# A fused two-layer kernel: copies of the attention's output sums two units later, turned maxima copied by ScalarE, scaled sums written by GpSimd

## The chip, the cores and the metric

One core of a Trainium2 chip runs the whole program. The metric is the device time of one execution in microseconds (us), as a median of several runs. Engines are named as in the profile: PE is TensorE (matmuls; PEld its weight loads), DVE is VectorE, ACT is ScalarE, POOL is GpSimd, SP is the engine that issues the DMAs.

## The reference, cut to what matters

Two layers over 2048 rows of 128 values: a recurrent memory with an expert FFN, then an encoder block with 16 attention heads and a ternary FFN. The change lies in the attention of the second layer. Its heads are cut out of the projections by a plain reshape, so that one tile of 128 rows gives one head of 2048 queries and keys with 8 values each:

```python
qm = q.reshape(d_batch * NB_HEADS, q_len, d_head)   # 16 heads, 2048, 8
km = k.reshape(d_batch * NB_HEADS, q_len, d_head)
vm = v.reshape(d_batch * NB_HEADS, q_len, d_head)
att = jnp.einsum('nqd,nkd->nqk', qm, km)
att = jax.nn.softmax(att, axis=-1)
...
att_out = jnp.einsum('nqk,nkd->nqd', att + batch_pos, vm)
```

The part with `batch_pos` is computed elsewhere in the kernel.

## The kernel before

Three phases follow each other: memory and FFN, attention, output. Only the attention phase is touched. It takes head after head in a loop of NTURN = 4 turns with HPT = 4 heads written out in each (index j). A head has NS = 32 steps (index s) with two score units each (u = 0 to 63).

**TensorE.** In each step it issues, in this order: a search (`ma`), the main and the rest part of two score units (`st`), and a second search (`mb`). A search is a 128x512 block of plain scores for a later head, of which only the maximum of each query is wanted. The score units write transposed scores (keys by queries) with the maximum already taken off, into four banks of PSUM. In every second step four value products (`av`, L1650) follow, which add the product of values and exponentials of four units into the bank OB. At s = 21 (`TURN`) the negated maxima of the next head are turned by a transpose (`mT`, L1591), and at s = 18 and s = 2 (`OUT`) the sums of a half of the queries, already copied to SBUF, are turned (`oT`, L1613); the ones at s = 2 are those of the second half of the head before.

**VectorE.** It reduces each search to a maximum (L1726), in order. In between: the negated maxima `nmx` at s = 19 (L1729), the copy of the turned maxima `nmT` at s = 21 (L1732), and for each half of the output the sums over four partial blocks at `OUT` (L1738), the reciprocal one step later (L1743), and the product of both, written to `att`, one more step later (L1747).

**ScalarE.** It takes the exponential of each unit (L1708), four units to a group, and twice a head it copies the bank OB to SBUF (`oc`, L1696): after unit 33 for the first half, and after unit 1 of the next head for the second (`FETCH`). The copy waits for the last value product of its half; the first value product of the next half waits for the copy, since they share the bank.

**GpSimd.** For each head it places the values (`vh`, L1823) and splits the turned maxima into three bf16 parts (L1797 to L1806), which SP then sends into the rows of the queries.

**Banks.** Searches, `mT` and `oT` take three banks of PSUM in turn, in the order of the names that `slots_of` lists. Whoever takes a bank waits for the reader of the name three places before it. As the four heads of a turn are written out, the count of names in a turn must be a multiple of three. Names that begin with `skip` stand for no instruction: the bank is passed over, and the next taker waits for the reader six places before it. Here each head has two of them behind `mT`, so that the next name, the first search of step 22, takes the bank of `mT`:

```python
names += [f"mT{j}", f"skip{j}a", f"skip{j}b"] if s == TURN else []
```

All engines wait on counters of steps (`Steps`): `now(name, m)` is the count after that name in turn m, `before` the same in the turn before.

Of the kernel before, what the change touches and what calls it, by code (L numbers as in the profile page):

```python
# [1437 lines left out]
def attention_phase(nc, ctx, sb, sem, ps, c, keep):  # L1438
# [11 lines left out]
    LAST = NS - 1 - AHEAD  # L1450
    TURN = LAST + 2
    RING = 4
    FETCH = (NU // 2 + 1, 1)
    OUT = (NS // 2 + 2, 2)
    NTURN = NT // HPT
    qb, kb, qs, ks, qk_loaded = keep["qb"], keep["kb"], keep["qs"], keep["ks"], keep["qk_loaded"]
    prob = sb("prob", [P, RING, QUAD, 512], F32)
# [18 lines left out]
    def slots_of(j):  # L1476

        names = []
        for s in SR:
            names += [f"ma{j}.{s}", f"mb{j}.{s}"]  # L1480
            names += [f"mT{j}", f"skip{j}a", f"skip{j}b"] if s == TURN else []
            names += [f"oT{j}{half}" for half in range(2) if s == OUT[half]]
        return names

# [29 lines left out]
    def dve_names(j):  # L1514
        names = []
        for s in SR:
            names += [f"ma{j}.{s}", f"mb{j}.{s}"]
            names += [f"nmx{j}"] if s == LAST else []
            names += [f"nmT{j}"] if s == TURN else []
            for half in range(2):  # L1520
                names += [f"{n}{j}{half}" for k, n in enumerate(("sum", "rec", "o")) if s == OUT[half] + k]
        return names

    def act_names(j):
        names = []
        for u in UR:
            names.append(f"e{j}.{u}")
            names += [f"oc{j}{half}" for half in range(2) if u == FETCH[half]]
        return names

    pe_s = Steps(sem("pe_b"), sum((pe_names(j) for j in JR), []))
    dve_s = Steps(sem("dve_b"), sum((dve_names(j) for j in JR), []))
    act_s = Steps(sem("act_b"), sum((act_names(j) for j in JR), []))
    pool_s = Steps(sem("pool_b"), sum(([f"vh{j}"] + [f"m{k}{j}" for k in range(4)] for j in JR), []))
    first = dict(pe=sem("first_pe"), dve=sem("first_dve"), pool=sem("first_pool"))
    last = dict(pe=sem("last_pe"), dve=sem("last_dve"), act=sem("last_act"))

# [40 lines left out]
    def _(pe):  # L1578
# [51 lines left out]

        with pe.Fori(0, NTURN) as m:
            for j in JR:
                def slot_free(name):

                    k = slot_names.index(name) - MR
                    if slot_names[k][:4] == "skip":
                        k -= MR
                    pe.wait_ge(dve_s.sem, (dve_s.now if k >= 0 else dve_s.before)(freed_by(slot_names[k]), m))

                def values(v):  # L1640

                    half = v // HV
                    if v % HV == 0:

                        pe.wait_ge(act_s.sem, act_s.now(f"oc{j}{1-half}", m))
                    if v == 0:
                        pe.wait_ge(pool_s.sem, at(pool_s, "vh", m, j))
                    for n in range(QUAD):
                        kt = (QUAD * v + n) % (NU // 2) // 2
                        ins = mm(ps[32 * n:32 * n + VW, OB, :], vh[:, j, kt, :], prob[:, v % RING, n, :],  # L1650
                                 start=(v % HV == 0), stop=(v % HV == HV - 1))
                    ins.then_inc(*pe_s.ends(f"av{j}.{v}"))

                for s in SR:
                    h, t = item(j, s)
                    if t == 0:

                        pe.wait_ge(qk_loaded[h % HPT], m * HEAD_LOADS + HEAD_LOADS * (1 + h // HPT))
                    slot_free(f"ma{j}.{s}")
                    search(h % HPT, t, 0, slot(f"ma{j}.{s}")).then_inc(*pe_s.ends(f"ma{j}.{s}"))  # L1660
                    (h0, u0), (h1, u1) = [((j + n // NU) % HPT, n % NU) for n in (2 * s + ER, 2 * s + ER + 1)]
                    if u0 == 0:

                        hold(pe, held, max_loaded[(j + 1) % HPT], m * 32 + 32 * (1 + (j + 1) // HPT))
                    hb, ub = score_slot_before(h0, u0)
                    pe.wait_ge(act_s.sem, act_s.now(f"e{hb}.{ub}", m))
                    scores_main(h0, u0)
                    hb, ub = score_slot_before(h1, u1)
                    pe.wait_ge(act_s.sem, act_s.now(f"e{hb}.{ub}", m))
                    scores_main(h1, u1)  # L1670
                    scores_rest(h0, u0).then_inc(*pe_s.ends(f"st{j}.{2*s+ER}"))
                    scores_rest(h1, u1).then_inc(*pe_s.ends(f"st{j}.{2*s+ER+1}"))
                    slot_free(f"mb{j}.{s}")
                    search(h % HPT, t, 1, slot(f"mb{j}.{s}")).then_inc(*pe_s.ends(f"mb{j}.{s}"))
                    if s % 2:

                        values(s // 2)
                    if s == TURN:
                        slot_free(f"mT{j}")
                        pe.wait_ge(dve_s.sem, dve_s.now(f"nmx{j}", m))  # L1680
                        turn_maxima(slot(f"mT{j}")).then_inc(*pe_s.ends(f"mT{j}"))
                    for half in range(2):
                        if s == OUT[half]:
                            slot_free(f"oT{j}{half}")
                            pe.wait_ge(act_s.sem, act_s.now(f"oc{j}{half}", m))
                            turn_output(half, slot(f"oT{j}{half}")).then_inc(*pe_s.ends(f"oT{j}{half}"))
# [6 lines left out]
    def _(act):  # L1693
        def fetch_output(half):

            return nc.scalar.copy(oq[:, half, :], ps[:, OB, :])  # L1696

        act.sem_inc(act_s.sem, act_s.credit())
        with act.Fori(0, NTURN) as m:
            for j in JR:  # L1700
                for u in UR:
# [7 lines left out]
                    for half in range(2):  # L1709
                        if u == FETCH[half]:  # L1710

                            act.wait_ge(pe_s.sem, at(pe_s, "av", m, j, HV - 1 if half == 0 else -1, NV))
                            fetch_output(half).then_inc(*act_s.ends(f"oc{j}{half}"))

        act.wait_ge(pe_s.sem, pe_s.now(f"av{HPT-1}.{NV-1}", NTURN - 1))
        fetch_output(1).then_inc(last["act"], 1)
# [2 lines left out]
    def _(dve):  # L1719
# [22 lines left out]

            return v.reciprocal(rec[:, half, :], osum[:, half, :, DH])  # L1743

        def output(half, head):

            return v.tensor_tensor(keep["att"][:, bass.ds(head * NC + (NC + half * HT), HT), :], osum[:, half, :, 0:DH],  # L1747
                                   rec[:, half, :].unsqueeze(2).broadcast_to((P, HT, DH)), ALU.mult)
# [10 lines left out]
        with dve.Fori(0, NTURN) as m:  # L1759
            for j in JR:  # L1760
                for s in SR:
# [4 lines left out]
                    if s == LAST:  # L1766
                        dve.wait_ge(dve_s.sem, dve_s.now(f"mb{j}.{s}", m))
                        minus_largest(j + 1, QB).then_inc(*dve_s.ends(f"nmx{j}"))
                    if s == TURN:
                        dve.wait_ge(pe_s.sem, pe_s.now(f"mT{j}", m))  # L1770

                        dve.wait_ge(pool_s.sem, at(pool_s, "m1", m, j - 1))
                        copy_turned(slot(f"mT{j}")).then_inc(*dve_s.ends(f"nmT{j}"))
                    for half in range(2):
                        if s == OUT[half]:
                            dve.wait_ge(pe_s.sem, pe_s.now(f"oT{j}{half}", m))
                            sums(half, slot(f"oT{j}{half}")).then_inc(*dve_s.ends(f"sum{j}{half}"))
                        if s == OUT[half] + 1:
                            dve.wait_ge(dve_s.sem, dve_s.now(f"sum{j}{half}", m))
                            inverse(half).then_inc(*dve_s.ends(f"rec{j}{half}"))  # L1780
                        if s == OUT[half] + 2:
                            dve.wait_ge(dve_s.sem, dve_s.now(f"rec{j}{half}", m))
                            output(half, m * HPT + (j - half)).then_inc(*dve_s.ends(f"o{j}{half}"))

        dve.wait_ge(last["pe"], 1)
        sums(1, SB).then_inc(last["dve"], 1)
        dve.wait_ge(last["dve"], 1)
        inverse(1).then_inc(last["dve"], 1)
        dve.wait_ge(last["dve"], 2)
        output(1, NT - 1).then_inc(last["dve"], 1)  # L1790

    @block.gpsimd
    def _(pool):
# [10 lines left out]

        def third_part():
            return p_.tensor_tensor(nms[:, 2, :], nmr[:], nms[:, 1, :], ALU.subtract)  # L1806

        split = (first_part, first_rest, second_part, third_part)
        p_.memset(vh[:], 0.0).then_inc(held, 1)
# [9 lines left out]
        with pool.Fori(0, NTURN) as m:  # L1819
            for j in JR:  # L1820

                hold(pool, held, pe_s.sem, pe_s.before(f"av{j}.{NV-1}", m))
                p_.tensor_copy(vh[:, j, :, 0:DH], keep["v"][:, bass.ds(m * (HPT * NC) + j * NC, NC), :]).then_inc(*pool_s.ends(f"vh{j}"))  # L1823

                hold(pool, held, max_loaded[j], m * 32 + 32)
                hold(pool, held, dve_s.sem, dve_s.now(f"nmT{j}", m))
                for k in range(4):
                    if k:
                        hold(pool, held, pool_s.sem, pool_s.now(f"m{k-1}{j}", m))
                    split[k]().then_inc(*pool_s.ends(f"m{k}{j}"))  # L1830
    for s in (pe_s, dve_s, act_s, pool_s):
        assert s.next == len(s.names)

# [255 lines left out]
```

## Time and profile before

| | us |
|---|---|
| median of 3 runs | 1295.43 |
| lowest, highest | 1292.44, 1296.65 |
| the profiled execution | 1297.69 |
| its span, first to last instruction | 1295.9 |
| TensorE, VectorE, ScalarE, GpSimd busy | 1127.3, 968.2, 714.0, 146.4 |
| mean granted clock of TensorE | 0.922 of full speed |

The span lies 1.8 us below the time of its own execution, and that execution 2.3 us above the median. Busy times are sums over phases with different limits; the attention is read from its own rows.

### The profile page before, as it was taken

The numbers are of one execution on the slowest core, as the hardware profiler recorded it, in microseconds if no ns is written. First come the engines' busy times: TensorE is split into PE (matmuls) and PEld (weight loads), VectorE is DVE, ScalarE is ACT, GpSimd is POOL, SyncE is SP. The second block draws the span as 40 slices with busy tenths as digits, with TensorE's granted clock in tenths as the row PEclk, the third lists the DMA queues.
The fourth block names the chain that finished last, engine by engine and source line by source line (L and its number), as shares of the span: only waits on it lengthen the run. The fifth ranks groups of instructions, "written<-read, shape, count | busy, mean of one in ns | idle before, by whom it ended". The sixth has DMA issues, their size and how long they took to land. (4 is left out here: it accounts for less than half of the span.)

```text
span 1295.9 us, 26288 instructions
## 1 busy us (share of the span) xinstructions
PE 1127.3 (87%) x7841; PEld 566.0 (44%) x7841; DVE 968.2 (75%) x1859; ACT 714.0 (55%) x1338; POOL 146.4 (11%) x254
## 2 busy tenths in 40 slices
PE   4899998997857678999998999989999989999843
PEld 2787887886625451333332333323333323333232
DVE  3634554646476646999997999979999979999855
ACT  1434343442212213777776777867877767787600
POOL 2231221411101101000000000000000000000042
PEclk9999998998667865999998999999999989999966
DMA  4030104040350624234223224411432321343201
GB/s 125 2 106 1 35 1 75 2 54 6 68 93 1 104 13 53 20 38 39 20 22 39 25 22 33 40 25 17 39 29 21 30 40 16 26 38 31 43 5 32
DMA packets 189167, 46.28 MB, mean 36 GB/s; under 512 B 172374, under 2 KB 185846, under 8 KB 189028
## 3 DMA queue, kind: packets, MB, share of 16 engines
q1 hardware_dynamic: 189028, 44.53, 26.9%
q8 instruction: 75, 1.23, 0.4%
q14 instruction: 64, 0.52, 0.2%
HBM read 37.45 MB, written 7.05 MB: 34 GB/s over the span
## 5 line engine op out<-in xcount | busy, mean ns | idle before, releaser
L1726 DVE TENSOR_REDUCE mxp<-ps 128x1 f32<-128x512 f32 x1048 | 657.7, 683 | 61.3 <-PE ps L1587 56.8
L1708 ACT ACTIVATE prob<-ps 128x512 f32<-128x512 f32 x1024 | 532.4, 605 | 125.2 <-PE ps L1608 125.2
L1650 PE MATMUL ps<-prob,vh 128*32 128x512 f32 x2048 | 276.2, 612 | 0.0
L1587 PE MATMUL ps<-kb,qb 64*128 64x512 bf16 x524 | 204.7, 391 | 16.6 <-DVE nmT L1732 8.4
L1602 PE MATMUL ps<-qs,ks 64*128 64x512 bf16 x514 | 199.3, 388 | 14.1 <-ACT prob L1708 14.1
L1587 PE MATMUL ps<-ks,qs 64*128 64x512 bf16 x524 | 204.4, 390 | 0.4 <-DVE mxp L1726 0.4
L1601 PE MATMUL ps<-qb,kb 64*128 64x512 bf16 x514 | 196.3, 382 | 2.9
L1608 PE MATMUL ps<-qb,kb 33*128 33x512 bf16 x514 | 197.4, 384 | 0.0
L1607 PE MATMUL ps<-qs,ks 33*128 33x512 bf16 x514 | 196.9, 383 | 0.0
L1587 PEld LDWEIGHTS ps<-kb,qb 64*128 64x128 bf16 x524 | 48.8, 93 | 267.4 <-DVE mxp L1726 208.7
L1194 ACT COPY lv<-ps 128x512 f32<-128x512 f32 (+1 forms) x96 | 52.7, 551 | 75.0 <-PE ps L601 74.6
L1797 POOL CAST nms<-nmT 16x128 bf16<-16x128 f32 x17 | 4.8, 284 | 675.0 <-DVE nmT L1732 675.0
L937 DVE TENSOR_TENSOR xs<-ps,xs 128x512 f32<-128x512 f32 x48 | 32.9, 685 | 62.2 <-PE ps L601 62.2
L1607 PEld LDWEIGHTS ps<-qs,ks 33*128 33x128 bf16 x514 | 48.5, 94 | 50.6 <-issue 1.1
L1089 DVE TENSOR_REDUCE mxp<-ps 128x1 f32<-128x1024 f32 x32 | 39.1, 1223 | 41.9 <-PE ps L785 41.9
L1587 PEld LDWEIGHTS ps<-ks,qs 64*128 64x128 bf16 x524 | 49.8, 95 | 46.8 <-DVE mxp L1726 44.0
L1650 PEld LDWEIGHTS ps<-prob,vh 128*32 128x32 f32 x2048 | 40.4, 108 | 64.9 <-issue 59.1
L1602 PEld LDWEIGHTS ps<-qs,ks 64*128 64x128 bf16 x514 | 47.7, 93 | 30.6 <-ACT prob L1708 30.3
L601 PE MATMUL ps<-xs,lv 128*128 128x128 f32 x384 | 59.5, 282 | 1.3 <-DVE xs L937 1.3
L1601 PEld LDWEIGHTS ps<-qb,kb 64*128 64x128 bf16 x514 | 48.5, 94 | 22.5 <-ACT prob L1708 14.2
L601 PEld LDWEIGHTS ps<-xs,lv 128*128 128x128 f32 x384 | 51.6, 198 | 2.6 <-DVE xs L937 1.5
L589 PE MATMUL ps<-lv 128*128 128x128 f32 x320 | 50.5, 280 | 0.0
(277 smaller groups left out, 1348.0 us busy)
## 6 DMA issues: line engine op xcount, KB each, us to landing
qb<-qk_parts SPq DMA_DIRECT2D x162, 32.0 KB
kb<-qk_parts SPq DMA_DIRECT2D x162, 32.0 KB
qs<-qk_parts SPq DMA_DIRECT2D x162, 32.0 KB
ks<-qk_parts SPq DMA_DIRECT2D x162, 32.0 KB
toeplitz<-rel_table SPq DMA_DIRECT2D x16, 320.0 KB, 5.2
qk_parts<-qkparts SPq DMA_DIRECT2D x16, 192.0 KB, 3.0
w1e<-in_ffn_w SPq DMA_DIRECT2D x8, 176.0 KB, 2.8
w3e<-in_ffn_w SPq DMA_DIRECT2D x8, 176.0 KB, 2.9
```

The lines of the kernel that those rows point to most:

```text
L589: mm(out[:, s * P:(s + 1) * P], NTr[s], N[s], start=True, stop=True)
L601: ins = mm(half(SOL, i)[:, s * P:(s + 1) * P], N[s], xin, start=True, stop=True)
L1089: v.tensor_reduce(keep["mxp"][:, 0, f, pair:pair + 1], PEAK.rearrange("p a t -> p (a t)"), AX.X, ALU.max).then_inc(*dve_m.ends(f"pk{n}"))
L1194: nc.scalar.copy(lv[:, i % 2, (k + 1) % 2, 0:width].rearrange("p a t -> p (a t)"), POWER[i % 2][:, 0:width * P]).then_inc(*act_m.ends(f"lv ...
L1587: return mm(ps[:, bank, :], queries[buf][rows, f * P:(f + 1) * P], keys[buf][rows, k0:k0 + 512], start=True, stop=True)
L1601: return mm(out, kb[j][0:TWIN, keys], qb[j][0:TWIN, queries], start=True, stop=False)
L1602: return mm(out, ks[j][TWIN:P, keys], qs[j][TWIN:P, queries], start=True, stop=False)
L1607: return mm(out, ks[j][0:PR - TWIN, keys], qs[j][0:PR - TWIN, queries], start=False, stop=True)
L1608: return mm(out, kb[j][TWIN:PR, keys], qb[j][TWIN:PR, queries], start=False, stop=True)
L1650: ins = mm(ps[32 * n:32 * n + VW, OB, :], vh[:, j, kt, :], prob[:, v % RING, n, :], start=(v % HV == 0), stop=(v % HV == HV - 1))
L1708: nc.scalar.activation(prob[:, u // QUAD % RING, u % QUAD, :], ps[:, EB + (j * NU + u) % ER, :], ACT.Exp).then_inc(*act_s.ends(f"e{j}.{u}"))
L1726: return v.tensor_reduce(mxp[:, h % 2, f, k:k + 1], ps[:, bank, :], AX.X, ALU.max)
```

## The change

Four edits in the attention phase. The copy of the bank OB comes two units later (after units 35 and 3). The copy of the turned maxima moves from VectorE to ScalarE, after unit 46 (`TURNED`). The two passed-over banks of each head go; one bank is passed over in every second head instead, at s = 15 (`SKIP`), which keeps the count a multiple of three. The products of sums and reciprocals are written by GpSimd, except the very last one after the loop, and VectorE's sums wait for GpSimd's product of the same half one head earlier.

```diff
-    FETCH = (NU // 2 + 1, 1)
+    FETCH = (NU // 2 + 3, 3)
     OUT = (NS // 2 + 2, 2)
+    SKIP = LAST - 4
+    TURNED = 2 * TURN + 4
...
-            names += [f"mT{j}", f"skip{j}a", f"skip{j}b"] if s == TURN else []
+            names += [f"mT{j}"] if s == TURN else []
+            names += [f"skip{j}"] if s == SKIP and j % 2 else []
...
+            names += [f"nmT{j}"] if u == TURNED else []
...
-    pool_s = Steps(sem("pool_b"), sum(([f"vh{j}"] + [f"m{k}{j}" for k in range(4)] for j in JR), []))
+    pool_s = Steps(sem("pool_b"), sum(([f"vh{j}", f"o{j}1"] + [f"m{k}{j}" for k in range(4)] + [f"o{j}0"] for j in JR), []))
...
-                    pe.wait_ge(dve_s.sem, (dve_s.now if k >= 0 else dve_s.before)(freed_by(slot_names[k]), m))
+                    steps = act_s if slot_names[k][:2] == "mT" else dve_s
+                    pe.wait_ge(steps.sem, (steps.now if k >= 0 else steps.before)(freed_by(slot_names[k]), m))
...
+        def copy_turned(bank):
+
+            return nc.scalar.copy(nmT[:], ps[0:NC, bank, 0:P])
...
+                    if u == TURNED:
+                        act.wait_ge(pe_s.sem, pe_s.now(f"mT{j}", m))
+
+                        act.wait_ge(pool_s.sem, at(pool_s, "m1", m, j - 1))
+                        copy_turned(slot(f"mT{j}")).then_inc(*act_s.ends(f"nmT{j}"))
...
-                    if s == TURN:
-                        dve.wait_ge(pe_s.sem, pe_s.now(f"mT{j}", m))
-
-                        dve.wait_ge(pool_s.sem, at(pool_s, "m1", m, j - 1))
-                        copy_turned(slot(f"mT{j}")).then_inc(*dve_s.ends(f"nmT{j}"))
...
                             dve.wait_ge(pe_s.sem, pe_s.now(f"oT{j}{half}", m))
+                            dve.wait_ge(pool_s.sem, pool_s.now(f"o{j-1}{half}", m) if j else pool_s.before(f"o{HPT-1}{half}", m))
                             sums(half, slot(f"oT{j}{half}")).then_inc(*dve_s.ends(f"sum{j}{half}"))
...
-                        if s == OUT[half] + 2:
-                            dve.wait_ge(dve_s.sem, dve_s.now(f"rec{j}{half}", m))
-                            output(half, m * HPT + (j - half)).then_inc(*dve_s.ends(f"o{j}{half}"))
...
+        def output(half, head):
+
+            return p_.tensor_tensor(keep["att"][:, bass.ds(head * NC + (NC + half * HT), HT), :], osum[:, half, :, 0:DH],
+                                    rec[:, half, :].unsqueeze(2).broadcast_to((P, HT, DH)), ALU.mult)
...
+                hold(pool, held, dve_s.sem, dve_s.now(f"rec{j}1", m))
+                output(1, m * HPT + (j - 1)).then_inc(*pool_s.ends(f"o{j}1"))
+
                 hold(pool, held, max_loaded[j], m * 32 + 32)
-                hold(pool, held, dve_s.sem, dve_s.now(f"nmT{j}", m))
+                hold(pool, held, act_s.sem, act_s.now(f"nmT{j}", m))
...
+                hold(pool, held, dve_s.sem, dve_s.now(f"rec{j}0", m))
+                output(0, m * HPT + j).then_inc(*pool_s.ends(f"o{j}0"))
```

## Rows read from the trace of the kernel before

**Rows 1.** The page, part 1: busy time, share of the span, instructions.

```profile
PE 1127.3 (87%) x7841; PEld 566.0 (44%) x7841; DVE 968.2 (75%) x1859; ACT 714.0 (55%) x1338; POOL 146.4 (11%) x254
```

**Rows 2.** Source view of L1732: count, ns min/median/max, first and last start.

```profile
L1732 DVE COPY nmT<-ps x17: 269/269/279, 489.9 to 1214.1; 16x128 f32<-16x128 f32 x17
```

**Rows 3.** Timeline of VectorE: start, length, instructions [idle before, releaser].

```profile
722.54 15.14 DVE L1726 TENSOR_REDUCE mxp<-ps 128x1 f32<-128x512 f32 x24 [0.48 <-PE ps L1587]
738.27 1.29 DVE L1726 TENSOR_REDUCE mxp<-ps 128x1 f32<-128x512 f32 x2 [0.59 <-PE ps L1587]
...
741.37 1.29 DVE L1726 TENSOR_REDUCE mxp<-ps 128x1 f32<-128x512 f32 x2 [0.23 <-PE ps L1587]
742.57 0.21 DVE L1747 TENSOR_TENSOR att_all<-osum,rec 128x64 f32 x1
742.71 16.33 DVE L1726 TENSOR_REDUCE mxp<-ps 128x1 f32<-128x512 f32 x26
759.62 1.29 DVE L1726 TENSOR_REDUCE mxp<-ps 128x1 f32<-128x512 f32 x2 [0.59 <-PE ps L1587]
...
762.72 1.29 DVE L1726 TENSOR_REDUCE mxp<-ps 128x1 f32<-128x512 f32 x2
...
765.26 0.27 DVE L1732 COPY nmT<-ps 16x128 f32<-16x128 f32 x1
```

**Rows 4.** Timeline of all engines in an undisturbed stretch, same columns.

```profile
748.44 0.39 PE L1587 MATMUL ps<-kb,qb 64*128 64x512 bf16 x1
...
749.09 2.06 ACT L1708 ACTIVATE prob<-ps 128x512 f32<-128x512 f32 x4 [0.42 <-PE ps L1608]
...
749.61 0.09 PEld L1587 LDWEIGHTS ps<-ks,qs 64*128 64x128 bf16 x1 [0.19 <-DVE mxp L1726]
...
749.93 1.07 PE L1650 MATMUL ps<-prob,vh 128*32 128x512 f32 x8
...
755.90 0.39 PE L1587 MATMUL ps<-kb,qb 64*128 64x512 bf16 x1
```

**Rows 5.** The same timeline at a copy of the output sums.

```profile
756.04 0.59 ACT L1696 COPY oq<-ps 128x512 f32<-128x512 f32 x1 [0.89 <-PE ps L1650]
...
756.52 3.05 ACT L1708 ACTIVATE prob<-ps 128x512 f32<-128x512 f32 x6
...
757.17 0.09 PEld L1602 LDWEIGHTS ps<-qs,ks 64*128 64x128 bf16 x1 [0.70 <-ACT prob L1708]
```

**Rows 6.** The timeline of all engines at the turned sums and maxima.

```profile
759.96 0.66 PE L1613 MATMUL ps<-ident,oq 128*128 128x128 f32 x4
...
764.78 0.28 PE L1591 MATMUL ps<-ident,nmx 128*16 128x128 f32 x1
...
765.59 0.39 PE L1587 MATMUL ps<-kb,qb 64*128 64x512 bf16 x1 [0.52 <-DVE nmT L1732]
...
766.01 11.23 DVE L1726 TENSOR_REDUCE mxp<-ps 128x1 f32<-128x512 f32 x18 [0.48 <-PE ps L1587]
...
767.58 0.28 POOL L1823 COPY vh<-v_all 128x128 f32 x1
```

**Rows 7.** The timeline of all engines at the start of a turn.

```profile
870.48 0.59 ACT L1696 COPY oq<-ps 128x512 f32<-128x512 f32 x1
...
870.94 3.08 ACT L1708 ACTIVATE prob<-ps 128x512 f32<-128x512 f32 x6
...
875.59 1.41 DVE L1726 TENSOR_REDUCE mxp<-ps 128x1 f32<-128x512 f32 x2 [1.68 <-PE ps L1587]
```

**Rows 8.** Groups by form, whole kernel: busy us, mean ns | idle before, releaser.

```profile
L1218 ACT COPY src<-ps 128x128 f32<-128x128 f32 x16 | 4.3, 266 | 23.3 <-PE ps L660 21.1 <-DVE xs L937 2.2
...
L1362 POOL TENSOR_TENSOR aqT<-kqT,arow 64x256 f32<-64x256 f32 x16 | 11.7, 748 | 44.4 <-PE ps L660 30.4 <-ACT kqT L1183 14.0
...
L1347 POOL TENSOR_TENSOR ctmp<-path,qk 128x4 f32<-128x4 f32 x4 | 0.8, 204 | 0.0
```

**Rows 9.** Waits, whole kernel: who for whom, us in total, times, longest.

```profile
POOL nms L1797 <- DVE nmT L1732: 675.0, 16, 48.3
```

More of the change, by code:

```diff
@@ L1518, in dve_names @@
             names += [f"nmx{j}"] if s == LAST else []
-            names += [f"nmT{j}"] if s == TURN else []
             for half in range(2):
-                names += [f"{n}{j}{half}" for k, n in enumerate(("sum", "rec", "o")) if s == OUT[half] + k]
+                names += [f"{n}{j}{half}" for k, n in enumerate(("sum", "rec")) if s == OUT[half] + k]
         return names
@@ L1743, in inverse, with last_output @@
             return v.reciprocal(rec[:, half, :], osum[:, half, :, DH])
-        def output(half, head):
+        def last_output(half, head):
             return v.tensor_tensor(keep["att"][:, bass.ds(head * NC + (NC + half * HT), HT), :], osum[:, half, :, 0:DH],
@@ L1780, in _ @@
                             inverse(half).then_inc(*dve_s.ends(f"rec{j}{half}"))
-                        if s == OUT[half] + 2:
-                            dve.wait_ge(dve_s.sem, dve_s.now(f"rec{j}{half}", m))
-                            output(half, m * HPT + (j - half)).then_inc(*dve_s.ends(f"o{j}{half}"))
         dve.wait_ge(last["pe"], 1)
+        dve.wait_ge(pool_s.sem, pool_s.now(f"o{HPT-1}1", NTURN - 1))
         sums(1, SB).then_inc(last["dve"], 1)
@@ L1789, in _ @@
         dve.wait_ge(last["dve"], 2)
-        output(1, NT - 1).then_inc(last["dve"], 1)
+        last_output(1, NT - 1).then_inc(last["dve"], 1)
     @block.gpsimd
```

## The prediction, made before the change was run

> **What bounds the kernel now.** I read the page's busy times first, then the source view of one line of the attention, then the timeline of VectorE alone over seven heads, and last the full timeline (all engines) around the places where VectorE had idled. The page only says that TensorE, VectorE and ScalarE are all much used [rows 1]; its chain of waits covers the end of the kernel and does not reach the heads. The source view of the turned maxima tells how long the attention lasts: 17 copies, the first at 489.9 and the last at 1214.1 us, 724.2 us for 16 heads [rows 2]. So a gain of 1 us per head is 16 us of the kernel.
>
> The VectorE timeline repeats itself: 722.54 to 766.01 is one head, 43.47 us [rows 3, 6]. The reader is to see long runs of reductions with no idle time in them, broken at five places. In the undisturbed stretch two score steps take (755.90 - 748.44) / 3 = 2.487 us [rows 4]; four reductions lie in them, and a run of 18 reductions goes at (11.23 - 0.69) / 17 = 0.620 us each, or 2.48 for four (0.69 is the length of a single one, the end of the pair at 738.27: 1.29 less one step of 0.60) [rows 3, 6]. VectorE sets the pace, and TensorE is barely ahead: its second search waits 0.19 us for a reduction, then come the value products, then the next search [rows 4]. In that state a head's 64 reductions would take 39.8 us. The rest, 3.7 us, is what the change can reach.
>
> I cut the head at the first reductions of steps 22, 2, 4, 18 and 20:
> - steps 22 to 2 (12 steps): 738.27 - 722.54 = 15.73 us, where six periods of 2.487 are 14.92. Lost: 0.81.
> - steps 2 to 4 (sums and reciprocal): 3.10 us.
> - steps 4 to 18 (14 steps): 759.62 - 741.37 = 18.25 against 17.41. Lost: 0.84.
> - steps 18 to 20 (sums, reciprocal, negated maxima): 3.10.
> - steps 20 to 22 (turned maxima): 766.01 - 762.72 = 3.29 against 2.49. Lost: 0.80 [rows 3, 6].
>
> **The copy of the output sums, two units later.** The losses of 0.81 and 0.84 end with VectorE idle 0.59 us for a search [rows 3]. The search is late because TensorE waited 0.70 us for an exponential, and that one because ScalarE, in order, stood 0.89 us before the copy, until the value products had ended [rows 5]. The copy took its place after the second exponential of a batch of four. Now it comes after the fourth. Measured from the start of a two-step period (748.44), the batch starts at 0.65 and takes 2.06, so it ends at 2.71; the products that the copy needs start at 1.49, and in the old trace the copy started 756.04 - 755.90 + 2.487 = 2.63 after the same point. So it finds them done. It then takes 756.52 - 756.04 = 0.48 of ScalarE, of which the idle 0.42 before the next batch covers nearly all [rows 4, 5]. Behind it stand exponentials that TensorE asks for two steps later; the value products of the next half, which must not start before the copy is done, start at 2.487 + 1.49 = 3.98, and the copy ends at about 3.3. Spare: 0.7. The loss goes whole, and VectorE's scaled sums (0.21 long, next start 0.14 after) go from the second stretch with it [rows 3]: I take 0.81 and 0.84. If the cover were gone, the price would be the delay beyond 0.7.
>
> At the start of each of the four turns of the loop the stretch is another: the copy there stands between two exponentials at 870.48 and 870.94 while everything waits on ScalarE, and VectorE starts step 2 only at 875.59 [rows 7]. Moving the copy frees at most those 0.46 us and at least nothing; TensorE has its own searches ahead there, so I take the middle, 0.23.
>
> Sum: 12 x 0.81 + 4 x 0.23 + 16 x 0.84 = 9.7 + 0.9 + 13.4 = 24.1 us (bounds 21 to 25).
>
> **The turned maxima by ScalarE, no passed-over banks.** Before, the first search of step 22 wrote the bank of the transpose and so waited for VectorE's copy: TensorE issued the transpose at 764.78, the search at 765.59, and VectorE went on at 766.01, 0.42 after it, having idled 0.48 [rows 6, 3]. Now the search takes the bank of step 21's first search, long reduced, and TensorE goes on as soon as the transpose is issued. One transpose holds it between 0.17 us (four of them in 0.66) and 0.28 (its own length) [rows 6]. Then the search is issued at 764.95 to 765.06 and reduced at 765.37 to 765.48, where VectorE would be free by 765.26 (the time of its old copy [rows 3]). Gain 0.53 to 0.64, of which I take 0.585: 16 x 0.585 = 9.4 us (8.5 to 10.2). The 0.80 isn't won whole, since transpose and products stay on the path.
>
> ScalarE now waits for that transpose with one exponential of its batch behind it. Transpose done about 765.10, copy 0.27 (nearest row: 128x128, 0.266; VectorE's own was 0.269 [rows 2, 8]), then the exponential, 0.6 (six of them take 3.05 and four 2.06, so 0.5 a step and 0.6 for one [rows 4, 5]): done about 765.97. TensorE asks for it in step 23, four matmul slots after the search; five lie between 748.44 and 749.61 [rows 4], so 0.21 to 0.23 each: at 765.81 to 765.98. It is up to 0.16 late, and the later search of that step has some 0.1 spare of its wait of 0.19 [rows 4]. Price 0 to 0.1 per head; I take nothing and keep 1.6 us for the range.
>
> The Trainium skill (PSUM — Partial Sum Buffer, "Engine vs sequencer instructions") says that the queues of ScalarE, VectorE and GpSimd are strictly first in, first out. The trace agrees: the wait of 0.89 in rows 5 held every exponential behind it. By that rule the same can come back at the new place, which is the last rival below.
>
> One bank is now skipped every second head, at step 15. The two searches behind it then wait for the reduction two before them, not three: the first is free anyway by 0.06, the second comes 0.1 late under a reduction still running. Nothing, at most 8 x 0.1.
>
> **The scaled sums by GpSimd.** 32 of them. On VectorE they are counted above. On GpSimd one costs between 0.20 (128x4) and 0.75 us (64x256), by size 0.33 [rows 8]; the engine stood 675 us before the split of the maxima [rows 9], and the next sums need the result a head later, about 40 us. Order on its queue: the first of the two stands ahead of the split but is ready some 18 steps earlier, the other behind it. The maxima's DMAs follow the split as before. Cost: nothing, if the two engines don't hold each other up. While GpSimd did its split and a copy of 128x128 (767.58), the 18 reductions kept their 0.620 [rows 6].
>
> The Trainium skill (SBUF — State Buffer, "Who interferes with whom") says that VectorE and GpSimd share a pair of ports as an exclusive lock, which a VectorE instruction with two SBUF inputs takes but a reduction doesn't. By it the price is nothing, and the trace agrees as far as that pace shows; a lock that also held reductions would give the contention rival.
>
> **How the sum stands.** 24.1 + 9.4 = 33.5 us (bounds 29 to 37). The profiled execution took 1297.69 us (span 1295.9), 2.3 above the median of the runs shown, 1295.43. So it would be 1264.2 against its own time and 1262 as a median. A head goes from 43.47 to 43.47 - 0.81 - 0.84 - 0.585 = 41.2 us.
>
> **The rivals.**
> - The wait only moves: TensorE's value products now wait for the later copy. For it: only one step pair lies between the two. Against: 0.7 us spare. Then 24.1 is lost and 9.4 stay: 1286.
> - Contention: GpSimd's products hold VectorE for as long as they run. For it: the trace has no GpSimd work of this shape beside reductions. Against: the pace above. 32 x 0.33 = 10.6 us back: 1273.
> - The turn costs no more than its four reductions, because TensorE has gained on VectorE: 16 x 0.2 more, 1259.
> - The change trades nothing: both waits are refilled by TensorE's own work, which is only just quicker than VectorE's: 1295. Against: after each stall the old trace falls back to 2.487 at once.
> - Slower: ScalarE's wait for the transpose. If the transpose came one step pair late (its bank or the maxima not free in time), ScalarE would stand 0.6 + 0.27 + 2.49 = 3.4 us. The old copy held it 0.89 + 0.48 = 1.37 and cost 0.82, so some 0.55 are covered; this would cost 2.8 per head, 45 us, net 1307. It decides from a hold of 0.55 + 33.5 / 16 = 2.6 us. Against: the transpose's bank is freed by step 20's reduction, and its input is ready two steps earlier, as before.
>
> **Chances.** A measurement of this kernel can tell about 0.3% (4 us) from no change. Forecast (1257 to 1267): 0.68. Turn for nothing, or a little more: 0.09. Contention or a partial hold on ScalarE (1268 to 1278): 0.11. The wait only moves: 0.05. Trades nothing: 0.03. Slower: 0.04. Faster 0.93, same 0.03, slower 0.04. The range reaches over the first two and most of the third: 1256 to 1273; the likeliest alone has 1257 to 1267.
>
> **What would show it.** VectorE's timeline without the idle 0.59 ahead of the sums, and 17.4 and 14.9 us in the two stretches; ScalarE's copy of the sums with an idle time near 0; no wait of a search for the turned maxima, VectorE's idle there at 0.1 to 0.25 and not 0.48; reductions at 0.62 beside GpSimd's products; heads of 41.2 us. Wrong would be: a value product or an exponential that waits for a ScalarE copy, reductions longer than 0.69, or turns of the loop whose start grows.

## The result and the profile after

The changed kernel takes 1264.6 us as a median (1263.18 to 1267.45, 4 runs), the one before, beside it, 1296.04. The ratio is 0.9754, 95% interval 0.9729 to 0.9779: 31.4 us less in the medians, 29 to 35 by the interval. Forecast were 1262 and 33.5 less. The profiled execution took 1263.68 (before 1297.69), 34.0 less.

The page's first part, as in [rows 1]: VectorE is busy for only 8 us less, TensorE for 18 us less although it does the same work.

```profile
PE 1109.3 (88%) x7841; PEld 565.2 (45%) x7841; DVE 960.0 (76%) x1811; ACT 713.4 (57%) x1354; POOL 155.1 (12%) x286
```

Two lines of the tile views bracket the attention: the first negated maxima begin it, the last sums end it. The columns are as in [rows 2]. First the kernel before, then the changed one:

```profile
L1729 DVE TENSOR_REDUCE nmx<-mxp x17: 186/219/221, 489.2 to 1211.3; 128x16 f32<-128x64 f32 x16, 128x16 f32<-128x32 f32 x1
...
L1738 DVE TENSOR_REDUCE osum<-ps x66: 220/222/233, 514.6 to 1228.5; 128x36 f32<-128x72 f32 x66
```

```profile
L1742 DVE TENSOR_REDUCE nmx<-mxp x17: 188/220/221, 487.0 to 1177.1; 128x16 f32<-128x64 f32 x16, 128x16 f32<-128x32 f32 x1
...
L1751 DVE TENSOR_REDUCE osum<-ps x66: 221/223/234, 512.4 to 1193.7; 128x36 f32<-128x72 f32 x66
```

The attention goes from 1228.5 - 489.2 = 739.3 to 1193.7 - 487.0 = 706.7 us, 32.6 less. The other 1.4 of the 34.0 lie outside it, in code that nobody touched. Below, "attention" is this length, since the phase ahead of it ends anywhere between 483 and 493 us in the profiles of this study.

VectorE's timeline over one head answers to [rows 3]:

```profile
709.63 16.24 DVE L1739 TENSOR_REDUCE mxp<-ps 128x1 f32<-128x512 f32 x26 [0.21 <-PE ps L1590]
725.79 0.36 DVE L1751 TENSOR_REDUCE osum<-ps 128x36 f32<-128x72 f32 x2
...
727.68 18.70 DVE L1739 TENSOR_REDUCE mxp<-ps 128x1 f32<-128x512 f32 x30 [0.23 <-PE ps L1590]
746.30 0.36 DVE L1751 TENSOR_REDUCE osum<-ps 128x36 f32<-128x72 f32 x2
...
748.27 2.44 DVE L1739 TENSOR_REDUCE mxp<-ps 128x1 f32<-128x512 f32 x4
750.93 16.24 DVE L1739 TENSOR_REDUCE mxp<-ps 128x1 f32<-128x512 f32 x26 [0.21 <-PE ps L1590]
```

The idle 0.59 us ahead of the sums are gone: the runs now go on through the two reductions that precede them (26 in place of 24, and 30 in place of 26, as no scaled sum stands in front of that run any more). Sums begin 1.21 us after those two, so steps 22 to 2 take 725.79 - 1.21 - 709.63 = 14.95 us (15.73 before), steps 4 to 18 take 746.30 - 1.21 - 727.68 = 17.41 (18.25), steps 20 to 22 take 750.93 - 748.27 = 2.66 (3.29 before; 2.70 in most heads after, 2.69 on average). A head has 41.3 us, 43.47 before.

ScalarE's timeline at the copy of the sums answers to [rows 5]: no idle time in front of it, where 0.89 us were.

```profile
719.83 2.07 ACT L1716 ACTIVATE prob<-ps 128x512 f32<-128x512 f32 x4 [0.42 <-PE ps L1611]
721.81 0.58 ACT L1700 COPY oq<-ps 128x512 f32<-128x512 f32 x1
722.32 2.06 ACT L1716 ACTIVATE prob<-ps 128x512 f32<-128x512 f32 x4
```

All engines at the turned maxima, as in [rows 6]:

```profile
709.00 0.28 PE L1594 MATMUL ps<-ident,nmx 128*16 128x128 f32 x1
...
709.21 0.39 PE L1590 MATMUL ps<-kb,qb 64*128 64x512 bf16 x1
...
709.39 0.26 ACT L1704 COPY nmT<-ps 16x128 f32<-16x128 f32 x1 [0.65 <-PE ps L1594]
...
710.18 0.09 PEld L1604 LDWEIGHTS ps<-qb,kb 64*128 64x128 bf16 x1 [0.32 <-ACT prob L1716]
...
711.71 0.28 POOL L1817 TENSOR_TENSOR att_all<-osum,rec 128x64 f32 x1
```

The search follows the transpose after 0.21 us and waits for nobody (0.81 before). ScalarE stands 0.65 us for the transpose, and TensorE then waits 0.32 us for the exponential behind the copy. GpSimd writes the scaled sums in 0.28 us.

### The profile page after: what moved, and what is told of

Same layout as the page of the kernel before. It is cut to its first block and busy times, and to the rows that moved or that the text cites. A ratio compares the mean times of both kernels' runs of the same rounds, so it can differ in the third digit from the quotient of the medians.

```text
span 1261.9 us, 26353 instructions
## 1 busy us (share of the span) xinstructions
PE 1109.3 (88%) x7841; PEld 565.2 (45%) x7841; DVE 960.0 (76%) x1811; ACT 713.4 (57%) x1354; POOL 155.1 (12%) x286
```

## The experiments

Each ratio is to the kernel before as it ran beside that run (medians of 1295.4 to 1297.2 us).

| kernel | attention, us | median, us | ratio to before (95%) |
|---|---|---|---|
| before | 739.3 | 1296.0 | 1 |
| changed (two profiles) | 706.7, 704.9 | 1264.6, 1262.1 | 0.9754 (0.9729 to 0.9779), 0.9747 (0.9716 to 0.9778) |
| e1 copy of the sums only | 714.0 | 1273.8 | 0.9819 (0.9781 to 0.9857) |
| e2 turned maxima only | 729.5 | 1288.4 | 0.9932 (0.9910 to 0.9953) |
| e3 scaled sums only | 738.3 | 1298.0 | 1.0004 (0.9983 to 1.0024) |
| e4, e11 changed, maxima copied by VectorE | 704.5, 704.6 | 1261.2, 1261.0 | 0.9724 (0.9689 to 0.9758), 0.9725 (0.9698 to 0.9752) |
| e5 copy a unit later | 713.9 | 1273.4 | 0.9814 (0.9779 to 0.9850) |
| e6 copy a unit earlier | 714.1 | 1273.5 | 0.9815 (0.9771 to 0.9859) |
| e7 more GpSimd work | 704.8 | 1258.8 | 0.9703 (0.9667 to 0.9738) |
| e8 maxima turned at step 22 | 712.2 | 1270.2 | 0.9795 (0.9760 to 0.9831) |
| e9 as e4, sums at odd steps | 704.8 | 1261.4 | 0.9733 (0.9696 to 0.9770) |
| e10 two edits | 705.0 | 1261.7 | 0.9724 (0.9695 to 0.9753) |

**e1: the copy of the sums alone**, on the kernel before.

```diff
-    FETCH = (NU // 2 + 1, 1)
+    FETCH = (NU // 2 + 3, 3)
```

> The kernel before with the copy of the output sums two units later, nothing else. If the loss is lifted where the prediction put it: VectorE's idle 0.59 us ahead of both sums gone, the stretches of 15.73 and 18.25 us at 14.9 and 17.5, the turned maxima as before (3.29), about 22 us less in all (24.1 less what VectorE's scaled sums had in it), 1274. If the wait only moves to the value products: a wait of theirs for the copy, and the time of before, 1296.

1273.8 us, 22.7 less than the kernel before beside it; the attention lost 25.3. VectorE's timeline:

```profile
716.83 16.21 DVE L1726 TENSOR_REDUCE mxp<-ps 128x1 f32<-128x512 f32 x26 [0.48 <-PE ps L1587]
732.96 0.36 DVE L1738 TENSOR_REDUCE osum<-ps 128x36 f32<-128x72 f32 x2
...
734.85 1.29 DVE L1726 TENSOR_REDUCE mxp<-ps 128x1 f32<-128x512 f32 x2 [0.22 <-PE ps L1587]
...
736.19 17.40 DVE L1726 TENSOR_REDUCE mxp<-ps 128x1 f32<-128x512 f32 x28
753.51 0.36 DVE L1738 TENSOR_REDUCE osum<-ps 128x36 f32<-128x72 f32 x2
...
758.69 16.21 DVE L1726 TENSOR_REDUCE mxp<-ps 128x1 f32<-128x512 f32 x26 [0.48 <-PE ps L1587]
```

The stretches are 14.92 and 753.51 - 1.21 - 734.85 = 17.45 us, with VectorE's scaled sum still in the second: this edit takes 0.81 and 0.80 of the losses, and the wait moved nowhere. A head has 41.86 us.

**e2: the turned maxima alone** (ScalarE's copy and the new order of banks).

```diff
-            names += [f"mT{j}", f"skip{j}a", f"skip{j}b"] if s == TURN else []
+            names += [f"mT{j}"] if s == TURN else []
+            names += [f"skip{j}"] if s == SKIP and j % 2 else []
...
+                        copy_turned(slot(f"mT{j}")).then_inc(*act_s.ends(f"nmT{j}"))
```

> The kernel before with the turned maxima copied by ScalarE and one passed-over bank in every second head, nothing else. If what counts is that TensorE need not wait for the copy: steps 20 to 22 in 2.65 to 2.76 us, not 3.29, 9 to 10 us less in all, 1286. If what counts is VectorE's work that goes: 16 x 0.27 = 4.3 us less, 1292. If ScalarE's wait holds up its exponentials: no gain or a loss.

The attention is 9.8 us shorter, the median 8.1. VectorE's timeline, from step 20 to step 20 of the next head:

```profile
762.94 1.29 DVE L1739 TENSOR_REDUCE mxp<-ps 128x1 f32<-128x512 f32 x2
...
805.86 1.29 DVE L1739 TENSOR_REDUCE mxp<-ps 128x1 f32<-128x512 f32 x2
```

A head has 42.92 us, 0.55 less, and VectorE's copy had taken 0.27. So it isn't VectorE's work (4.3 us in all) that came back.

**e3: the scaled sums alone.**

```diff
-                            output(half, m * HPT + (j - half)).then_inc(*dve_s.ends(f"o{j}{half}"))
...
+                output(1, m * HPT + (j - 1)).then_inc(*pool_s.ends(f"o{j}1"))
...
+                output(0, m * HPT + j).then_inc(*pool_s.ends(f"o{j}0"))
```

> The kernel before with the scaled sums by GpSimd, nothing else. If a removed instruction of VectorE is worth its slot in the run of reductions: 32 x 0.13 = 4 us less, 1292. If GpSimd's products hold up the reductions: 10 us more, 1306, with reductions longer than 0.69 us in the trace.

No change that can be measured (ratio 1.0004). The attention is 1.0 us shorter, less than the 1.8 by which the two profiles of the changed kernel differ. Neither theory. VectorE's timeline, where the two products used to stand:

```profile
712.98 2.48 DVE L1732 TENSOR_REDUCE mxp<-ps 128x1 f32<-128x512 f32 x4
715.44 0.28 DVE L1738 COPY nmT<-ps 16x128 f32<-16x128 f32 x1
716.20 15.14 DVE L1732 TENSOR_REDUCE mxp<-ps 128x1 f32<-128x512 f32 x24 [0.48 <-PE ps L1589]
...
735.03 17.63 DVE L1732 TENSOR_REDUCE mxp<-ps 128x1 f32<-128x512 f32 x28 [0.22 <-PE ps L1589]
753.25 1.29 DVE L1732 TENSOR_REDUCE mxp<-ps 128x1 f32<-128x512 f32 x2 [0.59 <-PE ps L1589]
```

Steps 4 to 18 take 18.22 us (18.25 before), the turn 716.20 - 712.98 = 3.22 (3.29): 0.10 per head, where I had given the two products 0.26. Most of what VectorE saved, it waited for TensorE instead.

**e4: the changed kernel, the maxima copied by VectorE, banks in the new order.**

```diff
-                        copy_turned(slot(f"mT{j}")).then_inc(*act_s.ends(f"nmT{j}"))
...
+                        copy_turned(slot(f"mT{j}")).then_inc(*dve_s.ends(f"nmT{j}"))
```

> The changed kernel with the copy of the turned maxima given back to VectorE; the order of banks stays the new one. If the gain at the turned maxima came from the order of banks alone: VectorE's copy (0.27 us) fits where VectorE would wait for the next search anyway (0.21 idle), and the time is that of the changed kernel to 0 to 1.5 us, 1264 to 1266. If ScalarE's taking over is what gained: 4 to 9 us more than the changed kernel, 1269 to 1274.

1261.2 us, under the changed kernel and under the 1264 to 1266 that I had expected. VectorE's timeline:

```profile
706.71 2.48 DVE L1733 TENSOR_REDUCE mxp<-ps 128x1 f32<-128x512 f32 x4
709.17 0.28 DVE L1739 COPY nmT<-ps 16x128 f32<-16x128 f32 x1
709.41 16.21 DVE L1733 TENSOR_REDUCE mxp<-ps 128x1 f32<-128x512 f32 x26
725.53 0.36 DVE L1745 TENSOR_REDUCE osum<-ps 128x36 f32<-128x72 f32 x2
```

The copy fills the time in which VectorE stood for the next search (0.21 idle in the changed kernel); the turn takes 709.41 - 706.71 = 2.70 either way. So the order of banks made the gain at the turn. Steps 22 to 2 take 14.92 us here and 14.95 with ScalarE's copy, so the late exponential costs some 0.03 per head.

**e5 and e6: the copy of the sums one unit later, one unit earlier**, on the changed kernel.

```diff
-    FETCH = (NU // 2 + 3, 3)
+    FETCH = (NU // 2 + 4, 4)      (e5)
+    FETCH = (NU // 2 + 2, 2)      (e6)
```

> The changed kernel with the copy of the output sums one unit later still, after units 36 and 4. If the room of the copy is what the prediction worked out (products start 3.98 us after the start of the period, the copy now ends at 4.2 to 4.3): the value products wait 0.3 us for it and VectorE loses 0.2 to 0.3 at each place, 7 to 10 us in all, 1272 to 1274. If the copy has no bearing on the products: 1264.

> The changed kernel with the copy of the output sums one unit earlier, after units 34 and 2. The copy should wait about 0.4 us for the value products with one exponential behind it, TensorE should wait about 0.35 us for that one, and VectorE lose about 0.3 at each place: 8 to 10 us in all, 1273 to 1275. If only the two exponentials of the old place mattered: 1264.

Both came as worked out: 1273.4 and 1273.5 us, with heads of 41.90 us, 0.64 over the changed kernel's. In e5 (ScalarE, TensorE, VectorE) the products wait for the copy:

```profile
749.74 0.58 ACT L1700 COPY oq<-ps 128x512 f32<-128x512 f32 x1
...
750.38 1.06 PE L1654 MATMUL ps<-prob,vh 128*32 128x512 f32 x8 [0.21 <-ACT oq L1700]
751.80 1.29 DVE L1739 TENSOR_REDUCE mxp<-ps 128x1 f32<-128x512 f32 x2 [0.29 <-PE ps L1590]
```

In e6 the copy waits for the products, and TensorE for the exponential behind it:

```profile
751.34 0.59 ACT L1700 COPY oq<-ps 128x512 f32<-128x512 f32 x1 [0.40 <-PE ps L1654]
...
752.47 0.09 PEld L1604 LDWEIGHTS ps<-qb,kb 64*128 64x128 bf16 x1 [0.51 <-ACT prob L1716]
...
754.44 1.29 DVE L1739 TENSOR_REDUCE mxp<-ps 128x1 f32<-128x512 f32 x2 [0.33 <-PE ps L1590]
```

The two waits pull from both sides. Of the units after which the copy was tried (1, 2, 3 and 4 past the half), only the third is free of both.

**e7: more work for GpSimd**, on the changed kernel. It computes nothing that the result needs.

```diff
+                for k in range(4):
+                    hold(pool, held, pool_s.sem, pool_s.now(f"x{k-1}{j}" if k else f"o{j}1", m))
+                    p_.tensor_tensor(extra[:], extra[:], extra[:], ALU.mult).then_inc(*pool_s.ends(f"x{k}{j}"))
```

> The changed kernel with four products of 128x1024 by GpSimd on a tile of its own in each head, right behind the scaled sums of the second half, beside undisturbed reductions. If GpSimd doesn't hold up reductions: the time of the changed kernel, 1264, and reductions at 0.62 us each beside the products. If it does: each product holds one or more reductions, 10 to 40 us more and reductions longer than 0.69.

Nothing is held up: 1258.8 us (1258.16 and 1259.53, the changed kernel's own runs begin at 1259.48) and an attention of 704.8, beside 706.7 and 704.9. One of the four products in GpSimd's timeline, and the run of reductions on VectorE beside them:

```profile
726.34 1.89 POOL L1843 TENSOR_TENSOR extra<-extra 128x1024 f32<-128x1024 f32 x1 [0.18 <-POOL att_all L1818]
```

```profile
725.79 18.70 DVE L1740 TENSOR_REDUCE mxp<-ps 128x1 f32<-128x512 f32 x30 [0.22 <-PE ps L1591]
```

The 30 reductions take 18.70 us as in the changed kernel, (18.70 - 0.69) / 29 = 0.621 each, with four products of 1.9 us beside them.

**e8: the maxima turned at step 22**, behind no value products.

```diff
-    TURN = LAST + 2
+    TURN = LAST + 3
```

> The changed kernel with the negated maxima turned one step later, at step 22 (no value products behind it), and copied after unit 48. If the rest of the loss at the turn (2.69 us for two steps, where undisturbed ones take 2.49) is the transpose on TensorE between value products and the next search: it hides in part in TensorE's wait for the reduction, 0.1 us per head, 2 us in all, 1262 to 1263, and ScalarE's copy waits no more. If VectorE alone bounds there: no change.

A miss: 1270.2 us, the attention 5.5 longer than the 706.7 and 7.3 longer than the 704.9 of the changed kernel. All engines at the turn:

```profile
713.97 0.28 PE L1594 MATMUL ps<-ident,nmx 128*16 128x128 f32 x1
...
714.98 0.09 PEld L1590 LDWEIGHTS ps<-ks,qs 64*128 64x128 bf16 x1 [0.27 <-DVE mxp L1739]
...
716.72 1.89 DVE L1739 TENSOR_REDUCE mxp<-ps 128x1 f32<-128x512 f32 x3 [0.60 <-PE ps L1590]
```

I had counted TensorE's time and forgotten the bank. Between an even and an odd step the transpose takes one of the three, so the search at 714.98 must wait for the reduction of step 22's second search, not its first; the value products stand behind it, and VectorE idles 0.60 us a step later. ScalarE's copy waits no more, as expected. Behind the value products of an odd step the search that follows the transpose waits for no reduction (709.21 in the changed kernel), so the same bank costs nothing there.

**e9: as e4, the sums turned at steps 19 and 3.**

```diff
-    OUT = (NS // 2 + 2, 2)
+    OUT = (NS // 2 + 3, 3)
```

> The changed kernel with the copy of the turned maxima back on VectorE and the output sums turned one step later, at steps 19 and 3, behind the value products. If the transposes' bank, taken between the two searches' reductions, is what costs at an even step (as the run with the maxima turned at step 22 suggests): the places of 3.10 us shrink by 0.05 to 0.15, 2 to 4 us less than with them at 18 and 2, 1257 to 1260. If TensorE's 0.6 us for four transposes is on the path wherever it stands: no change, 1261, or a loss where the negated maxima fall into the same step.

1261.4 us, no change. With the four transposes behind the value products, VectorE stands idle until they are done:

```profile
727.86 0.37 DVE L1745 TENSOR_REDUCE osum<-ps 128x36 f32<-128x72 f32 x2 [0.37 <-PE ps L1616]
```

The second theory: with 0.6 us of transposes the place costs the same at either step.

**e10: only two of the edits**, on the kernel before: the copy of the sums two units later and the new order of banks, both copies and products left on VectorE.

```diff
-    FETCH = (NU // 2 + 1, 1)
+    FETCH = (NU // 2 + 3, 3)
+    SKIP = LAST - 4
...
-            names += [f"mT{j}", f"skip{j}a", f"skip{j}b"] if s == TURN else []
+            names += [f"mT{j}"] if s == TURN else []
+            names += [f"skip{j}"] if s == SKIP and j % 2 else []
```

> The kernel before with only the copy of the output sums two units later and the new order of banks; the copy of the turned maxima and the scaled sums stay on VectorE. If these two carry the gain: a head of 41.4 us (14.9, 3.10, 17.45, 3.10 and 2.86 for the turn with one scaled sum and the copy in it), some 3 us more than the run without ScalarE, level with the changed kernel, 1263 to 1266. If the work taken from VectorE counts: 1270 or more.

1261.7 us, beside 1262.1 of the changed kernel and a little under the 1263 to 1266 that I had expected; attention 705.0 and 704.9. VectorE's timeline at the turn:

```profile
712.89 1.29 DVE L1728 TENSOR_REDUCE mxp<-ps 128x1 f32<-128x512 f32 x2
714.10 0.22 DVE L1749 TENSOR_TENSOR att_all<-osum,rec 128x64 f32 x1
...
715.43 0.27 DVE L1734 COPY nmT<-ps 16x128 f32<-16x128 f32 x1
715.62 16.19 DVE L1728 TENSOR_REDUCE mxp<-ps 128x1 f32<-128x512 f32 x26
```

With product and copy on VectorE the turn takes 715.62 - 712.89 = 2.73 us, 2.70 without them; I had expected 2.86. A head has 41.28. The new places of the copy and the new order of banks, four lines of the kernel, give all that can be measured of the change.

**e11 and e12: e4 and the changed kernel once more**, side by side.

> The changed kernel with the copy of the turned maxima on VectorE once more, beside the changed kernel on one chip: by the traces a head is 0.05 us shorter, so 1 us less; the 3.5 us less of the first run should be mostly scatter outside the attention.

> The changed kernel once more, beside the others: 1264, give or take 2.

1261.0 and 1262.1 us, with intervals that overlap by more than half. Whether VectorE or ScalarE copies the turned maxima can't be told from the times; in the traces a head is 0.04 to 0.05 us shorter with VectorE's copy. The changed kernel came within the 2 us that I had allowed.

## Why the prediction was right, and where it wasn't

**The copy of the sums.** Mechanism and size were right: 0.78 and 0.84 us per head in the two stretches (0.81 and 0.84 forecast). e5 and e6 show that the room behind the copy was as worked out.

**VectorE's scaled sums in that stretch.** Here a step failed: "go from the second stretch with it". I had 0.14 us per product in mind; e1 against the changed kernel gives 0.04 (17.45 and 17.41), e3 0.10 per head for both. The total held only because I took the loss of the stretch as a whole, 0.84, and e1 shows that the copy of the sums is 0.80 of it. Behind it stands a wrong sentence on the bound: "VectorE sets the pace". The prediction took the mean of a long run of reductions, 0.620 us, for VectorE's own pace, although it used 0.60 as the step of a pair itself. In e1, five reductions right behind the scaled sum, and five that begin a later period (VectorE):

```profile
736.19 3.08 DVE L1726 TENSOR_REDUCE mxp<-ps 128x1 f32<-128x512 f32 x5
...
739.87 3.18 DVE L1726 TENSOR_REDUCE mxp<-ps 128x1 f32<-128x512 f32 x5
```

Less the 0.69 of the last reduction, a period of four takes 2.39 us where VectorE has a delay to work off, and 2.49 where it has none. So VectorE could do a period in 2.39 and stands some 0.1 us in each for a search, a wait too short to be listed as idle time in the timeline. The 2.487 are those of a loop between the two engines. TensorE's weight loads in one period of the changed kernel:

```profile
735.89 0.09 PEld L1590 LDWEIGHTS ps<-ks,qs 64*128 64x128 bf16 x1 [0.20 <-DVE mxp L1739]
736.21 0.16 PEld L1654 LDWEIGHTS ps<-prob,vh 128*32 128x32 f32 x8 [0.23 <-issue]
737.21 0.09 PEld L1590 LDWEIGHTS ps<-kb,qb 64*128 64x128 bf16 x1 [0.84 <-DVE mxp L1739]
...
738.38 0.09 PEld L1590 LDWEIGHTS ps<-ks,qs 64*128 64x128 bf16 x1 [0.20 <-DVE mxp L1739]
```

From the second search to the value products it is 0.32 us, to the next search 1.00, to its reduction 0.42 (as in [rows 6]), then the reduction, 0.69, and 0.06 until the next second search, which had waited for it: 2.49 in all. A scaled sum delays VectorE by 0.13 us; about 0.1 of that is taken out of its wait in the next period, and 0.04 stays. What is taken from VectorE comes back as waiting in the same way.

**The turned maxima.** Right in size: 3.29 to 2.69 us, 0.60 against 0.585. The one passed-over bank that is left costs nothing: steps 4 to 18 take 17.41 us in the heads with it and in those without. The part that I gave to ScalarE is nil (e4, e10): the order of banks alone lets TensorE go on, and VectorE's own copy fits in its wait.

**ScalarE's wait.** The exponential was late by more than I gave it: TensorE waits 0.32 us, not up to 0.16. An exponential held up by a ScalarE copy is one of the signs that the prediction named for being wrong, and it is there; but its price, some 0.03 per head (e4), lies within the 0 to 0.1 that were allowed for it. The Trainium skill (PSUM — Partial Sum Buffer, "Engine vs sequencer instructions") says that ScalarE's queue is first in, first out; the trace agrees here, since the exponential behind the copy started only after the copy's wait of 0.65 us.

**The starts of the turns.** Mis-sized, and the size isn't settled: 0.23 per turn were forecast, 0.92 in all. From step 22 to step 4 (for the first turn, from the attention's first reduction) the four took 26.27, 26.16, 25.98 and 25.85 us before and 26.15, 25.05, 26.39 and 26.24 after: 0.43 less in all, two of them longer, which the prediction had named as a sign of being wrong. In the second profile of the changed kernel (e12) they took 26.16, 25.00, 25.99 and 25.01, 2.1 less. So these stretches scatter by more than the term, and they make nearly all of the 1.8 us between the two profiles. In these stretches TensorE, ScalarE or both begin the new turn 2 to 6 us after the old one's last work, by amounts that differ from turn to turn; the cause stays open.

**The sum.** 12 x 0.78 + 0.43 + 16 x 0.84 + 16 x 0.60 = 32.8 us, the attention's 32.6. The 33.5 of the prediction were 0.7 more: 0.5 at the starts of the turns, 0.4 in steps 22 to 2, less 0.2 at the turn. By the second profile the attention is 34.4 us shorter, and 33.5 is 0.9 too few. That the sum came so close is in part luck: the starts of the turns scatter by more than either difference.

**The rivals.** The wait that only moves is refuted at this place and shown at its neighbours (e5, e6). Contention is refuted: beside four products of 1.9 us on GpSimd the reductions of e7 kept their 0.621 us. The Trainium skill (SBUF — State Buffer, "Who interferes with whom") says that a reduction doesn't use the pair of ports that VectorE and GpSimd share; the trace of e7 agrees. The slower case, a transpose one pair late, didn't come up.

## What to carry to other kernels

Look for the places where a busy engine idles and follow each wait to the instruction that stands in a queue too early; the gain was there (25 us of the attention from one constant, 10 from the order of banks), not in the instructions that were taken from the busiest engine. The Trainium skill (Perfetto Trace Analysis, "Optimizing Scalar/DVE Operations") says that handing work to ScalarE or GpSimd may pay where VectorE is saturated. Here VectorE looked saturated, and handing two products and a copy per head to GpSimd and ScalarE brought nothing that can be measured (e3, e4, e10), because a loop between two engines, 4% longer than VectorE's own work (2.487 against 2.39 us), set the pace. Compare the pace of an engine right behind a delay with its pace elsewhere: if it is quicker there, it isn't the bound. A transpose that borrows a bank from a ring can cost by where it takes the bank: one of 0.28 us cost at least 5.5 us more in all a step later (e8), while four that take 0.66 us together cost the same at either step (e9).

## What the runs showed of the hardware that I had not expected

A two-input product of 128x1024 on GpSimd took 1.89 us (e7) and one of 128x64 took 0.28 to 0.30 (changed kernel), beside reductions that kept 0.621 us each. ScalarE's copy of 16x128 took 0.254 us, VectorE's 0.269 to 0.279. VectorE's reductions of 128x512 take 0.69 us but follow each other after 0.60 where nothing holds them (e1).
